# Hash weights, signs and one normalisation on GpSimd in place of VectorE

**Profiler page.** One profiled execution on the slowest core, in us unless ns is written; L12 is line 12 of the kernel. 1 busy time (PEld: TensorE's weight loads), 2 busy tenths in 40 slices (PEclk: granted clock), 3 DMA queues, 4 the chain that ended last, 5 costly groups with the idle time before them and its releaser, 6 DMA issues.

```text
span 118.4 us, 3211 instructions; the slowest of 8 cores (117.3 to 118.4 us)
## 1 busy us (share of the span) xinstructions
PE 110.0 (93%) x1128; PEld 64.5 (54%) x1133; DVE 79.2 (67%) x328; ACT 89.0 (75%) x153; POOL 24.9 (21%) x39
## 2 busy tenths in 40 slices
PE   5999999899999999999999989999999899999960
PEld 2325854443463434454554536475596798588950
DVE  2654899902009866950478895596889999989670
ACT  4224999799999999899989888969567784664630
POOL 4263300900000002320001800200504343241100
PEclk9999999999999999999999999999999999999999
DMA  2672622055810000000000000000000000000131
GB/s 71 165 163 97 218 51 50 22 200 124 179 57 3 6 0 6 0 0 0 6 0 8 0 0 0 6 0 0 6 0 0 3 0 8 0 0 0 47 117 30
DMA packets 4851, 4.85 MB, mean 41 GB/s; under 512 B 480, under 2 KB 4576, under 8 KB 4832
## 3 DMA queue, kind: packets, MB, share of 16 engines
q1 hardware_dynamic: 4832, 4.62, 14.1%
HBM read 2.78 MB, written 1.84 MB: 39 GB/s over the span
## 4 chain that ended last, share of the span: by engine, by line
PE 59%; DVE 9%; issue 6%; ACT 6%; POOL 2%; DVEq 0%; POOLq 0%
PE banks L785 17%; PE banks L766 10%; ACT e_buf L1029 5%; PE banks L889 4%; PE banks L874 4%; PE banks L678 3%; PE banks L837 3%; PE banks L798 3%; PE banks L811 2%; PE banks L881 2%; POOL rstd L599 2%; DVE xn L606 2%; PE banks L812 2%; PE banks L827 1%; PE banks L828 1%
## 5 line engine op out<-in xcount | busy, mean ns | idle before, releaser
L1029 ACT ACTIVATE e_buf<-banks 128x1024 f32<-128x1024 f32 x64 | 61.4, 1033 | 5.5 <-PE banks L766 5.1
L785 PE MATMUL banks<-e_buf,v_aug 128*32 128x256 f32 x512 | 33.6, 384 | 0.3 <-ACT e_buf L1029 0.3
L599 POOL TENSOR_TENSOR rstd<-mean_var,minus_half 128x2 f32<-128x2 f32 (+2 forms) x18 | 12.5, 694 | 75.2 <-DVE mean_var L1061 75.1
L766 PE MATMUL banks<-q,k 32*128 32x256 f16 x256 | 20.8, 273 | 0.8 <-ACT e_buf L1029 0.3
L785 PEld LDWEIGHTS banks<-e_buf,v_aug 128*32 128x32 f32 x512 | 13.7, 109 | 12.5 <-issue 5.3
L766 PEld LDWEIGHTS banks<-q,k 32*128 32x128 f16 x256 | 6.6, 92 | 18.0 <-ACT e_buf L1029 10.8
L606 DVE TENSOR_SCALAR xn<-x_all,mean_var,rstd 128x128 f32<-128x128 f32 x32 | 11.5, 397 | 3.9 <-POOL rstd L599 3.8
L1212 DVE COPY u_sb<-banks 128x512 f32<-128x512 f32 x8 | 5.5, 686 | 5.9 <-PE banks L785 5.9
L1054 DVE BATCH_NORM_STATS2 stats<-x_all 128x6 f32<-128x128 f32 x32 | 7.8, 284 | 1.2 <-DMA x_all<-x 1.0
L678 PE MATMUL banks<-ident,xn 128*128 128x128 f32 x32 | 7.3, 303 | 1.3 <-DVE xn L606 1.1
L678 PEld LDWEIGHTS banks<-ident,xn 128*128 128x128 f32 x32 | 4.0, 149 | 4.6 <-issue 3.4
(11 more groups left out here) (149 smaller groups left out, 185.0 us busy)
## 6 DMA issues: line engine op xcount, KB each, us to landing
k<-halves_dram SPq DMA_DIRECT2D x5, 128.0 KB, 3.2
q<-halves_dram SPq DMA_DIRECT2D x5, 128.0 KB, 3.9
halves_dram<-hi SPq DMA_DIRECT2D x2, 256.0 KB, 2.4
halves_dram<-lo SPq DMA_DIRECT2D x2, 256.0 KB, 2.6
rest_in<-w_rest SPq DMA_DIRECT2D x1, 448.5 KB, 6.8
out<-x_all SPq DMA_DIRECT2D x3, 128.0 KB, 1.8
x_all<-x SPq DMA_DIRECT2D x2, 128.0 KB, 2.7
x_all<-x SPq DMA_DIRECT2D x1, 256.0 KB, 6.2
```

The costliest lines, as they stand in the source:

```text
L599: nc.gpsimd.tensor_tensor(rstd[:, N.i, b, tiles], mean_var[:, N.i, b, tiles, 1], minus_half[:, 0:len(ts)], ALU.pow).then_inc(N.pow_ready, 1)
L766: last = nc.tensor.matmul(s_buf[pair][:, h, r * u.width:(r + 1) * u.width], k16[own, u.b, q, (kt0 + r) * P:(kt0 + r + 1) * P], q16[own, u. ...
L785: last = nc.tensor.matmul(to[32 * h:32 * h + 32, at * u.width:(at + 1) * u.width], v_aug[:, u.b, kt, q * HQ + h, :], e_buf[:, n % E_BUFS, ...
L1029: nc.scalar.activation(e_buf[:, n % E_BUFS, 2 * pair:2 * pair + 2, :], s_buf[pair], ACT.Exp, scale=SCALE_A / SPLIT ** 2).then_inc(HA.exp_d ...
```

**Timings so far.**

- time, median of 3 runs: 120.38 us (119.66 to 121.02)
- the profiled execution: 120.24 us, span of its slowest core 118.4 us
- TensorE matmul busy: 110.0 us (93%)
- ScalarE busy: 89.0 us (75%)
- VectorE busy: 79.2 us (67%), 328 instructions
- GpSimd busy: 24.9 us (21%), 39 instructions
- chain that ended last: TensorE 59%, VectorE 9%, ScalarE 6%, GpSimd 2% of the span
- granted TensorE clock, cores 0 to 7: 0.989 to 1.0

**Task.**

```python
x = x + attn_a(layernorm(x))       # 16 heads of 8, q = k, with a hash mask
x = x + ffn(layernorm(x))          # sigmoid gate times squared relu
x = x + attn_b(layernorm(x))       # causal, one head of 128
x = x + ffn(layernorm(x))

# the hash mask of attn_a, u = 0.75, hash_a of 8 + 2 numbers
max_norm = max over tokens of norm(qk)          # per head
xk  = qk * (u / max_norm)
nk2 = sum(xk * xk)
P = concatenate([xk, 0.5 - nk2, 0.5 - nk2 * nk2])
Q = concatenate([qk / norm(qk), 0, 0])
hq = Q @ hash_a >= 0
hk = P @ hash_a >= 0
mask = where(hq[query] == hk[key], 0, -10000)
```

**Patch.** The third piece's xn, the four small operations on the hash weights and the two signs of the dots (hq) are written by GpSimd. The comb steps of VectorE wait for a new semaphore, signs_ready, and hash_bits for hash_cols_ready. The path for inputs over a bound (ge_ steps), which these inputs don't take, is changed alike.

```diff
 VECTOR_ORDER
-pre_v:0 hash_weights pre_dot:0 pre_n2:0 pre_xn:2 pre_sel:1 pre_sel:2 pre_long:0 ...
+pre_v:0 pre_dot:0 pre_n2:0 pre_sel:1 pre_sel:2 pre_long:0 ...
 POOL_ORDER
-... pre_proj:0 hash_weights pads pre_norm:2 pre_bits:0 v_bias:0
-f_norm:F1.0 pre_bits:1 c_norm:0 f_norm:F1.1 ...
+... pre_proj:0 hash_weights pads pre_norm:2 pre_xn:2 pre_bits:0
+pre_sign:0 v_bias:0 f_norm:F1.0 pre_bits:1 pre_sign:1 c_norm:0 f_norm:F1.1 ...

+        def sign_bits(b):
+            nc.gpsimd.tensor_scalar(hq[:, b, 0], dots[:, b], 0.0, None, ALU.is_ge)
+            nc.gpsimd.tensor_scalar(hq[:, b, 1], dots[:, b], 0.0, None, ALU.is_lt).then_inc(HA.signs_ready, 1)

 pool_steps, hash_weights (behind the product hash_prod)
+                    one, two = (attn_in[:, ATTN_HASH + DH + n:ATTN_HASH + DH + n + 1] for n in range(2))
+                    nc.gpsimd.tensor_scalar(hash_cols[:, MINUS_1:MINUS_1 + 1], one, -1.0, None, ALU.mult)
+                    nc.gpsimd.tensor_scalar(hash_cols[:, MINUS_2:MINUS_2 + 1], two, -1.0, None, ALU.mult)
+                    nc.gpsimd.tensor_tensor(hash_cols[:, HASH_SUM:HASH_SUM + 1], one, two, ALU.add).then_inc(hash_cols_ready, 1)
+                    pool.wait_ge(hash_cols_ready, 1)
+                    nc.gpsimd.tensor_scalar(hash_cols[:, HALF_SUM:HALF_SUM + 1], hash_cols[:, HASH_SUM:HASH_SUM + 1], 0.5, None,
+                                            ALU.mult).then_inc(hash_cols_ready, 1)
+                elif name == "pre_xn":
+                    p, piece = step[1], PIECES[step[1]]
+                    if p == 2:
+                        pool.wait_ge(HA.pow_ready, p + 1)
+                        for t in piece.ts:
+                            last = nc.gpsimd.tensor_scalar(xn[:, HA.i, piece.b, t, :], x_all[:, piece.b, t, :], mean_var[:, HA.i, piece.b, t, 0:1],
+                                                           rstd[:, HA.i, piece.b, t:t + 1], ALU.subtract, ALU.mult)
+                        last.then_inc(HA.xn_ready, 1)
+                elif name == "pre_sign":
+                    b = step[1]
+                    pool.wait_ge(HA.dots_ready, 2 * (b + 1))
+                    sign_bits(b)

 hash_dots (VectorE)
-            ch.inc(nc.vector.tensor_scalar(hq[:, b, 0], dot, 0.0, None, ALU.is_ge))
-            ch.inc(nc.vector.tensor_scalar(hq[:, b, 1], dot, 0.0, None, ALU.is_lt))
 hash_bits (VectorE)
-            ch.sync_to("hash_cols")
+            ch.eng.wait_ge(hash_cols_ready, 2)
 vector_steps
                 elif name == "pre_xn":
                     p, piece = step[1], PIECES[step[1]]
-                    apply_norm(dve, HA, p, piece.b, piece.ts)
+                    if p < 2:
+                        apply_norm(dve, HA, p, piece.b, piece.ts)
-                elif name == "hash_weights":
-                    ... (the same four operations on VectorE)
                     if name == "comb":
+                        dve.wait_ge(HA.signs_ready, u.b + 1)
                         dve.wait_ge(HA.u_turned, g + 1)
```

More of the change, by code:

```diff
@@ L139 @@
 pre_norm:0 pre_xn:0 pre_norm:1 pre_turn:0 pre_xn:1 pre_proj:0 pre_turn:1 pre_sel:0 hash_sums pre_proj:1 pre_norm:2
[L140 to L153, removed]
@@ L154 @@
-f_aggr:F2.3 c_rec:4.3 relu:F2.1 f_v:F2.0 f_xn:F2.3 c_pv:4.3 f_norm:F2.4 f_aggr:F2.4 f_xn:F2.4 add:F2.0 sq:F2.2 f_v:F2.1
-add:F2.1 f_v:F2.2 add:F2.2 f_v:F2.3 add:F2.3 f_v:F2.4 add:F2.4
+pre_v:0 pre_dot:0 pre_n2:0 pre_sel:1 pre_sel:2 pre_long:0 c_form pre_turn:2 pre_len:0 pre_bits:0 pre_sel:3 pre_proj:2
+pre_v:1 evac:0 pre_n2:1 comb:0 comb_total:0 evac:1 comb_rec:0 fold pre_long:1 comb_ctx:0 comb_add:0 comb:1 comb_total:1
+comb_rec:1 comb_ctx:1 pre_dot:1 comb_add:1 evac:2 f_norm:F1.0 comb:2 f_aggr:F1.0 comb_total:2 pre_len:1 f_xn:F1.0
@@ new lines @@
+pre_bits:1 comb_rec:2 comb_ctx:2 evac:3 sq:F1.0 comb_add:2 comb:3 f_v:F1.0 comb_total:3 add:F1.0 evac:4 c_norm:0
+comb_rec:3 c_aggr:0 c_xn:0 comb_ctx:3 comb_add:3 f_norm:F1.1 cx:0 comb:4 f_aggr:F1.1 comb_total:4 comb_rec:4 f_xn:F1.1
+evac:5 cv:0 xt:F1.1 comb_ctx:4 c_bias:0 f_step:F1.1 comb_add:4 f_mix:F1.1 comb:5 comb_total:5 comb_rec:5 comb_ctx:5
+comb_add:5 f_norm:F1.2 f_aggr:F1.2 sq:F1.1 f_xn:F1.2 xt:F1.2 c_score:0.0 evac:6 f_v:F1.1 relu:F1.2 add:F1.1 sq:F1.2
+c_norm:1 f_v:F1.2 comb:6 c_rec:0.0 c_aggr:1 comb_total:6 add:F1.2 c_norm:2 comb_rec:6 c_aggr:2 comb_ctx:6 c_xn:1
@@ new lines @@
+comb_add:6 c_xn:2 evac:7 c_score:0.1 comb:7 comb_total:7 comb_rec:7 comb_ctx:7 c_bias:1 comb_add:7 c_rec:0.1
+f_norm:F1.3 f_norm:F1.4 f_aggr:F1.3 c_score:1.2 f_aggr:F1.4 f_xn:F1.3 c_score:1.3 f_xn:F1.4 f_step:F1.3 c_pv:0.0
+f_mix:F1.3 c_bias:2 c_pv:0.1 c_rec:1.2 c_score:2.0 c_score:2.1 c_rec:1.3 f_norm:F2.0 f_v:F1.3 f_aggr:F2.0 add:F1.3
+c_rec:2.0 c_norm:3 f_v:F1.4 c_aggr:3 c_rec:2.1 c_pv:1.2 f_xn:F2.0 add:F1.4 c_xn:3 c_norm:4 c_pv:1.3 c_aggr:4 c_pv:2.0
+f_norm:F2.1 c_xn:4 c_pv:2.1 f_aggr:F2.1 f_step:F2.0 c_bias:3 f_mix:F2.0 c_score:3.2 f_xn:F2.1 f_norm:F2.2 c_bias:4
@@ L156 @@
+c_score:4.3 c_rec:3.2 f_aggr:F2.2 f_step:F2.1 f_mix:F2.1 f_xn:F2.2 c_pv:3.2 f_norm:F2.3 f_aggr:F2.3 c_rec:4.3 relu:F2.1
+f_v:F2.0 f_xn:F2.3 c_pv:4.3 f_norm:F2.4 f_aggr:F2.4 f_xn:F2.4 add:F2.0 sq:F2.2 f_v:F2.1 add:F2.1 f_v:F2.2 add:F2.2
+f_v:F2.3 add:F2.3 f_v:F2.4 add:F2.4
 """
@@ L172 @@
 POOL_ORDER = """
-pre_norm:0 pre_xn:0 pre_norm:1 pre_turn:0 pre_xn:1 pre_proj:0 hash_weights pads pre_norm:2 pre_bits:0 v_bias:0
-f_norm:F1.0 pre_bits:1 c_norm:0 f_norm:F1.1 v_bias:1 c_xn:0 f_norm:F1.2 c_norm:1 c_norm:2 f_norm:F1.3 f_norm:F1.4
-c_xn:1 c_xn:2 f_norm:F2.0 c_norm:3 c_norm:4 c_xn:3 f_norm:F2.1 f_norm:F2.2 c_xn:4 f_norm:F2.3 f_norm:F2.4
+pre_norm:0 pre_xn:0 pre_norm:1 pre_turn:0 pre_xn:1 pre_proj:0 hash_weights pads pre_norm:2 pre_xn:2 pre_bits:0
+pre_sign:0 v_bias:0 f_norm:F1.0 pre_bits:1 pre_sign:1 c_norm:0 f_norm:F1.1 v_bias:1 c_xn:0 f_norm:F1.2 c_norm:1
+c_norm:2 f_norm:F1.3 f_norm:F1.4 c_xn:1 c_xn:2 f_norm:F2.0 c_norm:3 c_norm:4 c_xn:3 f_norm:F2.1 f_norm:F2.2 c_xn:4
+f_norm:F2.3 f_norm:F2.4
 """
@@ L444, in hash_ffn_causal_ffn @@
         w_256_ready, warm_ready = sem("w_256_ready"), sem("warm_ready")
-        hash_prod_ready = sem("hash_prod_ready")
+        hash_prod_ready, hash_cols_ready = sem("hash_prod_ready"), sem("hash_cols_ready")
         dve_step, flag_ready, attn_ready = sem("dve_step"), sem("flag_ready"), sem("attn_ready")
@@ L461, in __init__ @@
                  self.dots_ready, self.biased, self.halves_stored, self.v_aug_rest,
-                 self.token_max_ready, self.rows_summed, self.diag_ready, self.longest_spread) = (
+                 self.signs_ready, self.token_max_ready, self.rows_summed, self.diag_ready, self.longest_spread) = (
                     sem(f"{name}_{what}") for what in (
@@ L467, in __init__ @@
                         "u_turned", "u_read", "dots_ready", "biased", "halves_stored", "v_aug_rest",
-                        "token_max_ready", "rows_summed", "diag_ready", "longest_spread"))
+                        "signs_ready", "token_max_ready", "rows_summed", "diag_ready", "longest_spread"))
         class General:
@@ L473, in __init__ @@
                  self.n2_max_ready, self.longest_ready, self.staged, self.pairs_turned, self.pairs_ready, self.scores,
-                 self.max_ready, self.exp_done, self.p_turned, self.pT_ready, self.pv_done, self.head_done) = (
+                 self.max_ready, self.exp_done, self.p_turned, self.pT_ready, self.pv_done, self.head_done, self.dots_ready) = (
                     sem(f"{name}_{what}") for what in (
@@ L477, in __init__ @@
                         "n2_max_ready", "longest_ready", "staged", "pairs_turned", "pairs_ready", "scores",
-                        "max_ready", "exp_done", "p_turned", "pT_ready", "pv_done", "head_done"))
+                        "max_ready", "exp_done", "p_turned", "pT_ready", "pv_done", "head_done", "dots_ready"))
         def by_home(name, homes):
@@ L668, in pool_steps @@
                                             ALU.mult).then_inc(GE.product_ready, 1)
+                    pool.wait_ge(GE.dots_ready, b + 1)
+                    sign_bits(b)
                     pool.wait_ge(GE.n2_max_ready, b + 1)
@@ L1357, in vector_steps @@
                     dve.wait_ge(GE.product_ready, b + 1)
-                    ch.inc(nc.vector.reduce_sum(dots[:, b], q_hash, AX_X))
-                    ch.sync()
+                    nc.vector.reduce_sum(dots[:, b], q_hash, AX_X).then_inc(GE.dots_ready, 1)
+                    dve.wait_ge(GE.dots_ready, b + 1)
                     dve.wait_ge(GE.longest_ready, b + 1)
@@ L1364, in vector_steps @@
                     hash_bits(ch, b, n2[:, b], pair_bits[:, 0], pair_bits[:, 1], None)
+                    dve.wait_ge(HA.signs_ready, b + 1)
                     ch.sync()
```

**Outcome.** The edit cost 3.1% of the run time.

The changed kernel takes 124.44 us (median of 4 runs, 123.60 to 124.79) against 120.70 us (119.66 to 121.25) beside it: a ratio of 1.031, with a 95% interval of 1.026 to 1.036. A second measurement, on another occasion, gave 1.025 (1.019 to 1.032). It is slower by 3.1 to 3.7 us.

A forecast was written before the change was run, and what follows sets the result against it. VectorE was taken to bound the kernel at 14 to 23 us, TensorE and ScalarE after that; 120.38 us less 0.3 us from ScalarE's shorter wait gave about 120.1 us, range 119.3 to 121.2 us.

The forecast's parts named there:

- VectorE is what the others wait for at 14 to 23 us: From the hash dots to the last selection's shuffle at 22.08 us, VectorE works without a gap; ScalarE then waits 0.78 us.
- The change takes about 1.7 us off VectorE: VectorE loses four weight operations (0.15 us each), two signs (0.2 us together) and the 1.11 us normalisation, mostly off the path.
- the forecast gain of 0.3 us: VectorE reaches the transposes' copy 0.4 us sooner, bits and shuffle come 0.3 to 0.4 us sooner, ScalarE's wait shrinks equally.
- Four tiles of 128 columns take GpSimd 1.3 to 1.9 us: The third piece's normalisation on GpSimd, starting at 14.83 us, has xn ready at 16.1 to 16.7 us, against 16.17 before.
- The transposes stay where they were: TensorE's transposes of the third piece still start at 16.76 us, behind other TensorE work, despite the moved normalisation.
- The other side: At 0.65 us a GpSimd tile with VectorE slowed beside it, xn comes at 17.4 us, transposes 0.7 us later: 121.1 us.

**Why the prediction was wrong.**

The main cause of the loss is twofold, in parts of a like size (1.1% to 1.7% and 0.8% to 1.3%). First, GpSimd takes 3.16 us for a normalisation that takes VectorE 1.11 us, and TensorE, which works in a fixed order, waits for it 1.1 to 1.6 us; with this piece alone moved the kernel took 122.4 us against 121.0 us, a ratio of 1.011. Second, the change shortened VectorE's compiled program from 104,128 to 103,232 bytes, at which every core fetches one more 8 KB of instructions after its last instruction, and the time less the slowest core's span rose from 1.8 us to 3.3 and 3.6 us in two measurements; with VectorE's program brought to that length in the kernel before, by leaving out code that never runs, the kernel took 122.4 us against 121.3 us, a ratio of 1.013.

Point by point:

- *VectorE is what the others wait for at 14 to 23 us.* Right, and it was read one step short. TensorE reached the third piece's transposes 0.6 us after xn was complete (16.76 against 16.17 us), and that 0.6 us was all the slack there was for a slower normalisation.
- *The change takes about 1.7 us off VectorE.* Right in what is removed; it turned into 1.49 us of idle time ahead of the copy of the transposed piece. With weights and signs alone on GpSimd the ratio is 0.998 (0.994 to 1.003), which can't be told from nothing: VectorE then came to its normalisation 0.17 us sooner and had to wait for the power's end. With everything moved, the forecast gain of 0.3 us behind the normalisation became a loss.
- *Four tiles of 128 columns take GpSimd 1.3 to 1.9 us.* This is the step that failed. They take 3.16 us, 0.79 us each. The estimate took an addition of two tensors over 512 columns (1.28 us) and cut it by columns. The kernel before already had a row against that: the same engine's additions over 128 columns took 0.55 us each on the slowest core (0.50 to 0.55 us on all eight), so four would take 2.0 to 2.2 us.
```profile
L662 POOL TENSOR_TENSOR x_all<-x_all,rest_in 128x128 f32<-128x128 f32 x2 | 1.1, 546 | 0.0
```
  And an operation of another kind, a subtraction and a multiplication with two numbers per partition, has another price per column. On this engine the kind's instruction over one column took 0.21 us, one operation with a constant over 64 columns 0.38 us, and this one over 128 columns 0.79 us: an estimate from these rows is 2.7 ns a column for the one and 4.6 ns for the other, against 2.2 ns for two tensors ((1.28 - 0.72) / 256 columns, from the addition over 512 columns and a product over 256). The Trainium skill, page "GPSIMD Engine Reference", section "Engine selection", puts GpSimd at about half of VectorE's speed for two inputs and roughly at line rate for one; here the operation with one tensor input took 0.79 us against VectorE's 0.28 us, and the measurement decides.
- *The transposes stay where they were.* They did not: measured from the start of GpSimd's power, they came 1.52 us later, and everything from the copy of their result to the last shuffle 1.14 us later. With two tiles on each engine (1.61 us on GpSimd) they stayed on seven cores of eight, and the ratio was 1.000.
- *The other side: 0.65 us a tile, xn late, 121.1 us.* The right mechanism, with too small a price: 0.79 us, and a median span 1.2 us longer. With 3.16 us in it, the same sum gives about 121.6 us (an estimate: 14.83 + 3.16 is 1.2 us behind the 16.76 us of the transposes), so the price of a tile alone would not have given the measured time. The slowing of VectorE that it added was not seen: VectorE's two shuffles beside GpSimd's tiles took 0.42 and 0.68 us, as before the change.
- *Nothing but instructions on the path was priced.* The second part of the loss lies outside the spans, where neither the chain nor the timeline shows a row; what the trace shows there is the fetch behind each core's last instruction. The prediction put this at nothing, and no rival named it. What reveals it are the time and the span of the same execution.
- The obvious suspect beside these, the fall of TensorE's clock to 1.2 GHz behind the wait (a mean of 0.83 from 16 to 26 us on three of eight cores), was tested: with seven more products of a zero tile ahead of the transposes the clock stayed at 1.00 everywhere and the kernel took 124.5 us all the same, a ratio of 1.025 (1.020 to 1.030).

**What to carry to other kernels.**

Before work moves to another engine, find a row of the same instruction kind and of the same number of columns there; without one, let the range hold twice the price by columns (here it was 3.16 us against 1.3 us). Then compare not the busy times but the moment at which the first waiting engine in its fixed order wants the result: here it had 0.6 us to give, and half of the tiles fitted where all four did not. And subtract the span from the time in both runs: if that difference moves, part of the effect lies outside the instructions of the kernel. Here code that never runs gave it and took it away.

**What the runs showed of the hardware that was not expected.**

- The end of a run depends on the length of an engine's compiled program. At 103,232 bytes of VectorE program, in all four kernels that had it (one measured twice), every core of the traced execution fetched 8 KB of instructions 1.2 to 2.9 us after its last instruction, and the median time above the slowest span was 2.8 to 3.6 us; at 103,488 to 104,128 bytes, in the six others, the kernel before among them, there was no such fetch, and it was 1.8 to 1.9 us. GpSimd's length of 6,656 or 8,192 bytes made no difference to it. Where the boundary lies, why VectorE's is the program that matters, and why a few executions of the kernels with the late fetch stand only 1.9 to 2.0 us above the slowest span, stays open.
- Behind a wait of 1.1 to 1.4 us amid busy stretches the granted clock fell to one half (1.2 GHz) on three cores of eight, some 1 to 2 us after the wait's end, and not on others that waited as long: core 3 fell and core 5 did not, with 1.38 and 1.39 us of wait. The time didn't show it.
